# Value matmuls one step behind the scores in the second attention layer

**Trace summary.** One profiled execution on the slowest core, in us unless ns is written; L12 is line 12 of the kernel. 1 busy time (PEld: TensorE's weight loads), 2 busy tenths in 40 slices (PEclk: granted clock), 3 DMA queues, 4 the chain that ended last, 5 costly groups with the idle time before them and its releaser, 6 DMA issues. The chain is left out here.

```text
span 2716.8 us, 31248 instructions
## 1 busy us (share of the span) xinstructions
PE 2020.2 (74%) x11090; PEld 1361.3 (50%) x11090; DVE 1316.2 (48%) x2086; ACT 1010.1 (37%) x2122; POOL 489.6 (18%) x441
## 2 busy tenths in 40 slices
PE   7650899999997577766640686988989944799990
PEld 3330555555554466745420343545545434688880
DVE  3421876767773466634221564665656433122225
ACT  2120365666665433322210154555656720011111
POOL 2211000101011333321111011131122213300004
PEclk9875799999999788877765698999999975899995
DMA  3336533443410211123334835355465043456544
GB/s 131 150 132 150 81 59 59 79 79 64 95 33 17 98 39 39 39 76 148 134 123 143 108 45 77 45 78 92 64 108 77 22 145 137 150 188 198 188 159 128
DMA packets 128075, 269.85 MB, mean 99 GB/s; under 512 B 13856, under 2 KB 92608, under 8 KB 124320
## 3 DMA queue, kind: packets, MB, share of 16 engines
q1 hardware_dynamic: 114624, 235.52, 35.8%
q0 software_dynamic: 7632, 24.91, 3.0%
q10 hardware_dynamic: 5712, 8.00, 1.6%
HBM read 176.10 MB, written 89.67 MB: 98 GB/s over the span
## 5 line engine op out<-in xcount | busy, mean ns | idle before, releaser
L765 ACT ACTIVATE at_probs<-at_bank 128x512 f32<-128x512 f32 (+3 forms) x1536 | 694.3, 493 | 591.2 <-PE at_bank L919 571.8
L810 DVE TENSOR_REDUCE at_mx<-at_bank 128x2 f32<-128x1024 f32 (+3 forms) x640 | 696.2, 1115 | 334.7 <-PE at_bank L879 172.1
L879 PE MATMUL at_bank<-at_kst,at_qst 126*128 126x512 f32 (+3 forms) x1536 | 426.3, 377 | 261.0 <-DMA at_kst<-line_parts 151.7
L919 PE MATMUL at_bank<-at_qst,at_kst 128*128 128x512 f32 (+3 forms) x1536 | 534.7, 396 | 24.0 <-ACT at_probs L765 13.9
L879 PEld LDWEIGHTS at_bank<-at_kst,at_qst 126*128 126x128 f32 x1536 | 269.9, 205 | 326.3 <-issue 234.7
L919 PEld LDWEIGHTS at_bank<-at_qst,at_kst 128*128 128x128 f32 x1536 | 273.6, 191 | 308.9 <-ACT at_probs L765 249.1
L934 PE MATMUL at_bank<-at_probs,at_vaug 128*32 128x512 f32 (+3 forms) x3072 | 335.0, 509 | 0.6
L720 POOL TENSOR_SCALAR at_xr<-at_xr,at_mv,at_rstd 128x256 f32<-128x256 f32 x64 | 77.1, 1217 | 607.7 <-DVE at_rstd L798 607.7
L734 POOL TENSOR_SCALAR_AFFINE_SELECT at_probs<-at_probs 128x512 f32<-128x512 f32 x128 | 81.2, 635 | 570.6 <-ACT at_probs L765 570.6
L1557 PE MATMUL moe_bank<-moe_xsT,moe_w 128*128 128x256 f32 x736 | 164.1, 381 | 1.2 <-DVE moe_xsT L1466 1.2
L1364 ACT ACTIVATE moe_hid<-moe_bank,moe_small 128x256 f32<-128x256 f32 x92 | 38.5, 470 | 336.9 <-PE moe_bank L1557 336.9
(11 more groups left out here) (181 smaller groups left out, 1956.6 us busy)
## 6 DMA issues: line engine op xcount, KB each, us to landing
qk_parts<-pj_nat SPq DMA_DIRECT2D x128, 256.0 KB
moe_w<-e_w1T SPq DMA_DIRECT2D x23, 1024.0 KB, 5.5
moe_w<-e_w2T SPq DMA_DIRECT2D x23, 1024.0 KB, 5.5
v_parts<-pj_values SPq DMA_DIRECT2D x8, 2048.0 KB, 22.2
at_qst<-qk_parts SPq DMA_DIRECT2D x32, 512.0 KB
at_kst<-qk_parts SPq DMA_DIRECT2D x32, 512.0 KB
at_vaug<-v_parts SPq DMA_DIRECT2D x26, 512.0 KB, 15.9
pj_xin<-x POOLq DMA_DIRECT2D x10, 1024.0 KB, 11.0
```

Of the source, the lines that this page charges most:

```text
L765: nc.scalar.activation(probs[:, s % 3, j, off:], bank[:, e % 3, off:], ACT.Exp, scale=SCALE).then_inc(s_ex, 1)
L810: nc.vector.tensor_reduce(out=into, in_=src[:, :, 0:nj * w].rearrange("p b (n w) -> p b n w", n=nj), axis=AX.X, op=ALU.max).then_inc(s_rd, 1)
L879: ins = nc.tensor.matmul(dst[:, par, a * w:a * w + w], qst[G % NBUF][0:RMAX, j, qt * P:(qt + 1) * P], kst[G % NBUF][0:RMAX, j, c * BLK:c * ...
L919: nc.tensor.matmul(bank[:, e % 3, off:], kst[G % NBUF][:, j, kt * P:(kt + 1) * P], qst[G % NBUF][:, j, qb * BLK + off:(qb + 1) * BLK], sta ...
```

**Starting point.**

- median of 3 runs: 2722.62 us (2721.83 to 2732.27)
- profiled execution: 2718.41 us, its span 2716.8 us
- granted TensorE clock over the span: 0.857
- PE busy: 2020.2 us, 74%
- PEld busy: 1361.3 us, 50%
- DVE busy: 1316.2 us, 48%
- ACT busy: 1010.1 us, 37%
- POOL busy: 489.6 us, 18%

**Computes.**

```python
qkv = (x @ Wqkv + bqkv).reshape(B, T, 3, H, dh)
std_logits = jnp.einsum('bhid,bhjd->bhij', q, k) * dh ** (-0.5)
p1 = (x @ W1p).reshape(B, T, H, 4)
p2 = (x @ W2p).reshape(B, T, H, 4)
lines_h = jnp.transpose(plucker_lines(p1, p2), (0, 2, 1, 3))
Jlines = lines_h @ _J6.T
plucker_bias = jnp.einsum('bhic,bhjc->bhij', lines_h, Jlines)
logits = std_logits + plucker_bias * plucker_scale[None, :, None, None]
causal = jnp.triu(jnp.ones((T, T), bool), 1)
logits = jnp.where(causal[None, None], -jnp.inf, logits)
attn = jax.nn.softmax(logits, axis=-1)
out = jnp.einsum('bhij,bhjd->bhid', attn, v)
...
return out @ Wout + bout
```

**Change tried.**

`PVLAG`, the distance in steps between the scores and the value matmuls, becomes 1 in layer 1, as it is in layer 0. Three places follow from it: the step whose probabilities `values` takes on TensorE, the steps behind which ScalarE copies a finished output (`copy_output`), and the value matmuls left over after the last step (one step's in place of two). The number of probability buffers (three) and all else stay.

```diff
@@ -577,7 +577,7 @@
         SCALE = float(DH) ** -0.5
         NLD = 4 if layer == 0 else 8
         NSHL = 32
-        PVLAG = 1 if layer == 0 else 2
+        PVLAG = 1
         NW = 1 if layer == 0 else 2
         RMAX = P - 2
         RALL = P
```

**Estimate beforehand.** TensorE was taken as the bound in the second attention. 10 us for the mask, about a third taken back by DMA stalls, and nothing from the other side sum to +7 us: 2729 us, range 2717 to 2750 us.

**Effect.** The kernel needs nearly the same time, 0.33% more.

| | before | after |
|---|---|---|
| median of 20 runs each | 2725.94 us | 2733.86 us |
| lowest, highest | 2719.55, 2732.27 us | 2725.49, 2755.17 us |
| ratio, 95% interval | | 1.0033 (1.0019 to 1.0047) |
| profiled execution | 2718.41 us | 2740.45 us |
| granted TensorE clock | 0.857 | 0.861 |

The medians lie 7.9 us apart; the ratio says 0.33%, which is 9 us, and its interval excludes no change. The profiled executions lie 22 us apart; that is more than the runs do, because the one of before is faster than all 20 runs and the one of after among the slower ones. So what each profile shows by itself is of use stretch by stretch, not in its total.

What follows compares the result with a forecast made beforehand.

Steps and rivals of the forecast that it cites:

- TensorE is the bound there: In the second attention stretch TensorE was taken as the bound, busy 523.8 of 590 us, ScalarE only 337.6 us.
- the price is what is left of the mask when TensorE arrives: At a diagonal step's value matmuls, TensorE pays what remains of GpSimd's 0.64 us of masking after the last exponential.
- 0.08 us a diagonal step: Estimated wait of the value matmuls for the mask, averaged per diagonal step; over 128 of 192 steps, 10 us.
- one wait of 0.4 us in five pairs: Of five mask and value matmul pairs in a timeline stretch, only the second, 0.24 us apart, would cost 0.4 us.
- A third is absorbed by the DMA stalls: Waits between a group's start and its DMA stall vanish in the stall; this takes back about a third.
- Nothing on the other side pays: Output copy and load of the next values come one step sooner, but TensorE waits for neither: no gain.
- The way to faster: Value matmuls beside scores of nearer width match ScalarE's and TensorE's work better in a step; worth little, faster 0.08.
- The waits would feed themselves: Waiting for the mask delays the next exponentials and mask; 128 diagonal steps at 0.4 us, 51 us, about 2774 us; slower 0.22.

**Why the prediction was right, and where its terms were not.**

**The main cause.** One step behind, a step with a diagonal block can't start its value matmuls before GpSimd's mask is over, and TensorE, the busiest engine there, arrives too early for it in many of the 128 such steps. That wait costs about 18 us: the kernel took 2733.86 us with the mask (ratio 1.0033 to the kernel before) and 2717.51 us with mask and wait left out (0.9965), 0.68% between the ratios. The profiles agree and show the place. From the first to the last exponential the second attention took 651.3 us with the mask and 630.6 us without, and 17.5 of these 20.7 us lie between the start of the score ahead of the value matmuls and their own start. With the masking made twice as long the ratio became 1.0147, while two steps behind the same doubling gave 0.9988. With the mask split by heads, so that only 0.29 us of it is left after the last exponential, the kernel one step behind took 2722.28 us, 0.9989, and 3.8 of the 17.5 us were left. Against the 18 us stand some 9 us that the shorter lag gains by itself; what is measured, +0.33%, is the difference.

**TensorE is the bound there, and the price is what is left of the mask when TensorE arrives: right.** This is why an idle moment of TensorE costs its full length. The value matmuls, which had waited 0.3 us in 590 us of the stage, waited 9.9 us in as many, and their earliest start lay 0.14 us behind the end of the mask, which they met in 57 of the 128 steps. In the timeline of the changed kernel (start us, us), mask and value matmuls:

```profile
1868.80 0.64 POOL L734 TENSOR_SCALAR_AFFINE_SELECT at_probs<-at_probs 128x512 f32<-128x512 f32 x1 [1.80 <-ACT at_probs L765]
...
1869.58 0.64 PE L934 MATMUL at_bank<-at_probs,at_vaug 128*32 128x256 f32 x8 [0.47 <-ACT at_probs L765]
```

**Its size, 0.08 us a diagonal step and 10 us in all: too small, and this is the step that failed.** The prediction counted what is left of the 0.64 us of masking and took it from one wait of 0.4 us in five pairs. What it missed is the handover: from the start of a mask to the start of the value matmuls it took 0.78 us at least, not 0.64 us. The small sample did no harm, and that was luck: over all 127 pairs of the trace of before, set one step closer, those short of 0.64 us are short by 10.0 us in all, the very 10 us of the estimate, though single groups of up to eight pairs range from 0.1 to 1.7 us. With 0.78 us the same pairs, 55 of them too short, give 16.6 us, 0.13 us a step, and the measured figure is 17.5 us.

**A third is absorbed by the DMA stalls: the mechanism is real, but it took nothing off here.** TensorE stalls some 50 us in that stage until the line rows of a later group land, and the prediction let these stalls take back a third of the price, 3 us. With the doubled mask the value matmuls waited 58.4 us in place of 12.8 us and the stalls for the line rows fell from 47.1 us to 32.3 us, a third of what was added. For the real change no such share can be seen: those stalls took 47 to 52 us in the profiles two steps behind and 46 to 48 us in those one step behind with no mask, one mask or a mask by heads, with 47.1 us for one mask and 47.7 us for none. The stretch lost more than the 12.8 us of waits, 20.7 us, not less. The rest stands in the busy time of TensorE, 576.1 us against 567.9 us over the same stretch, since the end of a matmul is modelled and the score ahead of a wait counts as busy for a part of it: by the starts of the matmuls the delay ahead of the value matmuls is 17.5 us. The other 3.2 us are spread over all kinds of matmuls.

**Nothing on the other side pays: wrong.** The output copies and the loads of the values come one step sooner, and the prediction put the gain from all that at nothing. Without the mask the kernel one step behind was faster than the kernel before both times it was built, at 0.9965 and, with the load of the values put back to its old time, at 0.9962; two steps behind it was level, 1.0001 and 1.0006. So without a mask the shorter lag gains 0.36% to 0.44%, 9 to 12 us, where the forecast had put nothing; with the mask, the 18 us of its wait less the 9 us measured leave the same. The way to faster that it named, scores and values of like width in a step, may have 1.6 us of that, which is all that the spans of the attention itself show. Some 5 us lie behind it, in the opening of the experts' stage, which nobody changed. It started at half clock after some 35 us of idle time in all ten profiles; it took 28 to 31 us in four of five profiles one step behind and 35 to 38 us in the rest, by how long the full clock then lasted. Over all executions the granted clock has a median of 0.8605 one step behind (60 executions) and 0.857 two steps behind (109). The Trainium skill, "TensorE: Matmul & The Clock Gate", Part 1, puts it that "the default state is throttled, and activity releases the throttle"; this opening agrees, at half clock after the idle time and at full clock some microseconds into the transposes. It fell back under work, though, and why the lag of a stage that is over should bear on it is not shown: the cause of this gain stays open.

**The waits would feed themselves, 2774 us: did not happen.** The distances of the trace of before, merely set one step closer, foretold 16.6 us of waiting, and 17.5 us came; for the doubled mask the same count, with 1.37 us, the smallest distance from the start of the first of its two masks, gives 64.4 us, and 65.1 us came. So a wait moves what follows it without making the next wait longer. It took the doubled mask to come near the 2774 us, with 2769.52 us.

**The sum.** +7 us was forecast and +9 us by the ratio measured (7.9 us by the medians, 2733.86 against 2725.94 us over 20 runs each), but by terms that were off in opposite senses: +10 for the mask was 18, -3 for what the stalls absorb was nothing, and 0 for the other side was -9. That the sum came out near is luck; the mask as the price was right, the account of its size and of the gain was not.

**What to carry to other kernels.**

A shorter distance between producer and consumer can be paid at a helper in between, here a mask of 0.64 us on a third engine. Add the handover to its own time: 0.14 us of it, left out, made 16.6 us look like 10.0 us. Take the smallest distance from the helper's start to the consumer's start in a case where the wait binds, and count the pairs that fall short of it over the whole stage. Compare starts, not waits: the listed waits showed 12.8 of 17.5 us. Where such a helper is in the way, split it so that only its last piece follows the last producer: that alone took back the loss, though GpSimd then spent 1.18 us a step in place of 0.64 us and 3.8 us of waiting stayed. And before a forecast of a small sum is called understood, run the change with the suspected cost left out: here that showed a gain hidden behind the loss, most of it in a later stage that nobody had changed.

**What the runs showed of the hardware.**

A mask (affine select) of 128 partitions took 0.64 us for 4 x 128 columns and 0.29 us for 128: by these two, an estimate, about 0.18 us are fixed and 0.9 ns go to a column, so four pieces cost GpSimd 1.18 us in place of 0.64 us. From its end to the start of the value matmul that waited for it 0.14 us passed at the least.

The end of a program can move by 9 us through the clock: the same experts' stage, entered after 34.7 to 35.2 us of idle TensorE in all ten profiles, took 522.3 to 531.7 us from the last exponential of the attention ahead of it, of which 28.2 to 37.7 us went to its opening. In a 16 us window of that opening, with TensorE busy throughout, the granted clock was 0.50 in one kernel and 0.78 in another.
